# A graph layer on one core: the first half's rows gathered from the raw input and normalized in place

### What is the reference?

```python
h = jnp.maximum(_layernorm(x, axis=-1), 0.0)       # x: 3125 x 96, float32
# _L0_gnn_ref(h, ...), 103125 edges sorted by dst, 17 attributes each:
a = jax.nn.relu(edge_attr @ W1.T + b1)
w = a @ W2.T + b2
msg = w * h[src]
agg = jax.ops.segment_sum(msg, dst, num_segments=3125)
out = x + jax.nn.relu(h @ Ws.T + bs + agg @ Wn.T + bn)
```

### What does the change do?

GpSimd gathers the sixteen tiles of the very first half from `x` itself instead of `h_rows`, as soon as their indices are there, and only then waits for the store of h. VectorE takes the statistics of the gathered rows block by block (`raw_statistics`, ahead of the block's message), ScalarE takes the square root and normalizes the four tiles in place with relu (`raw_normalize`, after the block's relu), and the message waits for that. GpSimd normalizes no column of h any more: VectorE has 13 of the 25 instead of 12, ScalarE 12 instead of 10. ScalarE issues the load of the first indices, and clears the aggregate `aggT`, which GpSimd did.

```diff
-SHARES = [(5, 3, 1), (3, 4, 1), (4, 3, 1)]
+SHARES = [(5, 4), (4, 4), (4, 4)]
...
-                sp.dma_start(idx_sb[k][:, :], src[h]).then_inc(idx_in[k], 16)
+                if not (known(u) and h == 0):
+                    sp.dma_start(idx_sb[k][:, :], src[h]).then_inc(idx_in[k], 16)
...
-            pool.memset(aggT[:, :], 0.0).then_inc(agg_zero, 1)
-
-            def gather(u, k, tiles):
+
+            def gather(u, k, tiles, rows=h_dram):
                 pool.wait_ge(idx_in[k], 16 * u + 16)
                 wait_count(pool, msg_done, HALF * (2 * u + k - 1))
                 pool.nop(nofuse=True)
                 for j in range(tiles):
                     pool.indirect_dma_start(
-                        g_sb[k][:, j, :], None, h_dram[:, :],
+                        g_sb[k][:, j, :], None, rows[:, :],
                         bass.IndirectOffsetOnAxis(ap=idx_sb[k][:, j:j + 1], axis=0)
                     ).then_inc(gathered[HALF * k + j // BLOCK], 16)
 
 
-            pool.wait_ge(scale_done, 1)
-            for q, (c0, c1) in enumerate(CHUNKS):
-                p0 = c1 - SHARES[q][2]
-                for c in range(p0, c1):
-                    last = nc.gpsimd.tensor_scalar(tmp_n[:, c, :], x_sb[:, c, :], stat[:, 1, c:c + 1],
-                                                   stat[:, 3, c:c + 1], ALU.subtract, ALU.mult)
-                last.then_inc(p_step, 1)
-                pool.wait_ge(p_step, q + 1)
-                nc.gpsimd.tensor_scalar(h_sb[:, p0:c1, :], tmp_n[:, p0:c1, :], 0.0, None,
-                                        ALU.max).then_inc(h_pool, 1)
+            gather(0, 0, HTILES, rows=x)
             pool.wait_ge(h_out, 32 * len(CHUNKS))
-            gather(0, 0, HTILES)
             gather(0, 1, HTILES - PEG[1])
...
-            act.wait_ge(eps_set, 1)
+            act.dma_start(idx_sb[0][:, :], src[0]).then_inc(idx_in[0], 16)
+            act.wait_ge(eps_set, 2)
             a.activation(eps[:, 1:2], eps[:, 0:1], ACT.Sqrt)
+            a.copy(aggT[:, :], eps[0:D, 2:3].broadcast_to([D, AGGW])).then_inc(agg_zero, 1)
...
+            def raw_normalize(q):
+
+                tiles = slice(q * BLOCK, (q + 1) * BLOCK)
+                act.wait_ge(raw_var, q + 1)
+                a.activation(raw_stat[:, 5, tiles], raw_stat[:, 4, tiles], ACT.Sqrt, bias=eps[:, 0:1],
+                             scale=1.0 / D).then_inc(raw_std, 1)
+                act.wait_ge(raw_shift, q + 1)
+                for j in range(q * BLOCK, (q + 1) * BLOCK):
+                    last = a.activation(g_sb[0][:, j, :], g_sb[0][:, j, :], ACT.Relu, bias=raw_stat[:, 0, j:j + 1],
+                                        scale=raw_stat[:, 3, j:j + 1])
+                last.then_inc(raw_done, 1)
+
...
                 relu(u, s)
+                if known(u) and u == 0 and s < HALF:
+                    raw_normalize(s)
...
+            v.memset(eps[:, 2:3], 0.0).then_inc(eps_set, 1)
...
+            def raw_statistics(q):
+
+                tiles = slice(q * BLOCK, (q + 1) * BLOCK)
+                dve.wait_ge(gathered[q], landed(0, q))
+                for j in range(q * BLOCK, (q + 1) * BLOCK):
+                    last = v.bn_stats(raw_stats[:, j, :], g_sb[0][:, j, :])
+                last.then_inc(raw_step, 1)
+                dve.wait_ge(raw_step, 3 * q + 1)
+                mean_e, mean_o = raw_stats[:, tiles, 1], raw_stats[:, tiles, 4]
+                v.tensor_tensor(raw_stat[:, 0, tiles], mean_e, mean_o, ALU.add)
+                v.tensor_tensor(raw_stat[:, 1, tiles], mean_e, mean_o, ALU.subtract).then_inc(raw_step, 1)
+                dve.wait_ge(raw_step, 3 * q + 2)
+                v.tensor_tensor(raw_stat[:, 2, tiles], raw_stats[:, tiles, 2], raw_stats[:, tiles, 5], ALU.add)
+                v.tensor_tensor(raw_stat[:, 3, tiles], raw_stat[:, 1, tiles], raw_stat[:, 1, tiles],
+                                ALU.mult).then_inc(raw_step, 1)
+                dve.wait_ge(raw_step, 3 * q + 3)
+                v.scalar_tensor_tensor(raw_stat[:, 4, tiles], raw_stat[:, 3, tiles], D / 4.0, raw_stat[:, 2, tiles],
+                                       ALU.mult, ALU.add).then_inc(raw_var, 1)
+                v.tensor_scalar(raw_stat[:, 1, tiles], raw_stat[:, 0, tiles], 0.5, None, ALU.mult).then_inc(raw_mean, 1)
+                dve.wait_ge(raw_mean, q + 1)
+                dve.wait_ge(raw_std, q + 1)
+                v.reciprocal(raw_stat[:, 3, tiles], raw_stat[:, 5, tiles]).then_inc(raw_scale, 1)
+                dve.wait_ge(raw_scale, q + 1)
+                v.scalar_tensor_tensor(raw_stat[:, 0, tiles], raw_stat[:, 1, tiles], -1.0, raw_stat[:, 3, tiles],
+                                       ALU.mult, ALU.mult).then_inc(raw_shift, 1)
+
             def message(u, s):
                 b, k, q = UNIT * u + s, s // HALF, s % HALF
                 dve.wait_ge(l2_done, b + 1)
                 dve.wait_ge(gathered[s], landed(u, s))
+                if known(u) and b < HALF:
+                    dve.wait_ge(raw_done, b + 1)
...
                 if before:
+                    if known(pu) and UNIT * pu + ps < HALF:
+                        raw_statistics(ps)
                     message(pu, ps)
```

More of the change, by code:

```diff
@@ L136, in gnn_layer @@
         ones = sb("ones", [P, P])
-        eps = sb("eps", [P, 2])
+        eps = sb("eps", [P, 3])
+        raw_stats = sb("raw_stats", [P, HTILES, 6])
+        raw_stat = sb("raw_stat", [P, 6, HTILES])
         idx_sb = [sb(f"idx{k}", [P, HTILES], i32) for k in range(2)]
@@ L166, in gnn_layer @@
         w_in, dst_in, h_out, stored = (sem(n) for n in ("w_in", "dst_in", "h_out", "stored"))
-        v_step, p_step = sem("v_step"), sem("p_step")
+        v_step = sem("v_step")
         ones_set, iota_set, agg_zero, const_rows, idents = (
@@ L173, in gnn_layer @@
         whi_done, wr_done, wmid_done, w1_ready = (sem(n) for n in ("whi_done", "wr_done", "wmid_done", "w1_ready"))
-        h_dve, h_act, h_pool = (sem(n) for n in ("h_dve", "h_act", "h_pool"))
+        h_dve, h_act = sem("h_dve"), sem("h_act")
+        raw_step, raw_var, raw_mean, raw_std, raw_scale, raw_shift, raw_done = (
+            sem("raw_" + n) for n in ("step", "var", "mean", "std", "scale", "shift", "done"))
         base_read, own_rows, eps_set = sem("base_read"), sem("own_rows"), sem("eps_set")
@@ L267, in _ @@
             for q, (c0, c1) in enumerate(CHUNKS):
-                for part in (h_dve, h_act, h_pool):
+                for part in (h_dve, h_act):
                     sp.wait_ge(part, q + 1)
@@ L355, in _ @@
             act.wait_ge(shift_done, 1)
-            for (c0, c1), (dve_cols, act_cols, _) in zip(CHUNKS, SHARES):
+            for (c0, c1), (dve_cols, act_cols) in zip(CHUNKS, SHARES):
                 for c in range(c0 + dve_cols, c0 + dve_cols + act_cols):
@@ L417, in _ @@
                     act.wait_ge(h_dve, len(CHUNKS))
-                    act.wait_ge(h_pool, len(CHUNKS))
                     a.copy(h_part[:, :, 0], h_sb[:, :, :]).then_inc(hhi_done, 1)
@@ L647, in _ @@
                                    ALU.mult).then_inc(shift_done, 1)
-            for (c0, _), (dve_cols, _, _) in zip(CHUNKS, SHARES):
+            for (c0, _), (dve_cols, _) in zip(CHUNKS, SHARES):
                 c1 = c0 + dve_cols
@@ L807, in _ @@
                     dve.wait_ge(h_act, len(CHUNKS))
-                    dve.wait_ge(h_pool, len(CHUNKS))
                     v.tensor_tensor(tmp_n[:, :, :], h_sb[:, :, :], h_part[:, :, 0], ALU.subtract).then_inc(hr_done, 1)
```

### Where does the old version spend its time?

One profiled execution on the slowest core, in us unless ns is written; L12 is line 12 of the kernel. 1 busy time (PEld: TensorE's weight loads), 2 busy tenths in 40 slices (PEclk: granted clock), 3 DMA queues, 4 the chain that ended last, 5 costly groups with the idle time before them and its releaser, 6 DMA issues.

```text
span 884.8 us, 24916 instructions
## 1 busy us (share of the span) xinstructions
PE 838.6 (95%) x8048; PEld 754.7 (85%) x8048; DVE 558.1 (63%) x2235; ACT 315.3 (36%) x530; POOL 645.7 (73%) x674
## 2 busy tenths in 40 slices
PE   0589999999999999999999999999999999999997
PEld 0478888889889898889889889888888888888897
DVE  6666666666666666566666666665666666666651
ACT  3624333333343333333334333333343343333330
POOL 4877777777777777777777777777777777777750
PEclk9889999999999999999999999999999999999997
DMA  5223232232222232232232222222322222322211
GB/s 158 48 54 72 53 67 58 55 69 55 54 70 55 54 71 53 55 69 55 54 70 53 55 69 55 60 64 53 67 58 53 68 56 53 71 53 55 55 33 55
DMA packets 44689, 53.90 MB, mean 61 GB/s; under 512 B 19851, under 2 KB 33254, under 8 KB 44676
## 3 DMA queue, kind: packets, MB, share of 16 engines
q0 software_dynamic: 21088, 32.43, 18.8%
q1 hardware_dynamic: 23588, 21.31, 7.8%
HBM read 51.29 MB, written 2.40 MB: 61 GB/s over the span
## 4 chain that ended last, share of the span: by engine, by line
PE 91%; POOL 3%; issue 2%; DVE 1%; DMA 1%; SPq 0%; DVEq 0%; ACT 0%; POOLq 0%
PE ps_g L519 52%; PE ps_l L492 17%; PE ps_ag L504 10%; PE ps_t L477 5%; PE ps_l L485 5%; POOL gathered L306 3%; PE ps_l L606 1%; DMA x_sb<-x_in 1%; PE ps_g L606 1%; DVE pick L707 1%; DMA h_rows<-h_sb 0%; PE ps_l L468 0%; POOL tmp_n L316 0%; PE ps_g L468 0%; POOL h_sb L320 0%
## 5 line engine op out<-in xcount | busy, mean ns | idle before, releaser
L306 POOL DMA_INDIRECT gathered<-h_rows,idx x659 | 637.3, 967 | 205.2 <-issue 194.4
L519 PE MATMUL ps_g<-h_part,pick 125*128 125x288 bf16 x3675 | 681.6, 286 | 8.0 <-DVE gathered L726 1.8
L519 PEld LDWEIGHTS ps_g<-h_part,pick 125*128 125x128 bf16 x3675 | 353.8, 115 | 42.8 <-DVE gathered L726 18.8
L718 DVE TENSOR_TENSOR msg<-ps_l,gathered 128x384 f32<-128x384 f32 x202 | 112.7, 558 | 293.3 <-PE ps_l L492 288.3
L492 PE MATMUL ps_l<-w_sb,relu 97*128 97x96 f32 x1616 | 287.7, 261 | 0.0
L492 PEld LDWEIGHTS ps_l<-w_sb,relu 97*128 97x128 f32 x1616 | 266.1, 191 | 21.7
L381 ACT COPY stackT<-ps_t 122x512 bf16<-122x512 bf16 x202 | 118.3, 586 | 438.8 <-PE ps_t L477 435.8
L707 DVE TENSOR_SCALAR pick<-srcx 125x384 bf16<-125x384 f16 x1250 | 261.2, 277 | 0.4
L504 PEld LDWEIGHTS ps_ag<-hot,msg 128*96 128x96 f32 x1616 | 228.9, 163 | 20.4 <-issue 0.5
L504 PE MATMUL ps_ag<-hot,msg 128*96 128x32 f32 x1616 | 223.1, 220 | 0.5 <-DVE aggT L746 0.5
L387 ACT ACTIVATE relu<-ps_l 96x512 f32<-96x512 f32 x202 | 120.6, 597 | 3.1 <-PE ps_l L485 3.1
(11 more groups left out here) (73 smaller groups left out, 121.6 us busy)
## 6 DMA issues: line engine op xcount, KB each, us to landing
gathered<-h_rows,idx POOLq DMA_INDIRECT x659, 2.5
srcb<-src_rows SPq DMA_DIRECT2D x50, 187.5 KB
nat<-attr_half SPq DMA_DIRECT2D x51, 136.0 KB
out_rows<-h_sb SPq DMA_DIRECT2D x5, 234.4 KB
idx<-src_half SPq DMA_DIRECT2D x51, 8.0 KB
x_sb<-x_in SPq DMA_DIRECT2D x2, 336.0 KB
h_rows<-h_sb SPq DMA_DIRECT2D x2, 336.0 KB
dst_sb<-dst_tiles SPq DMA_DIRECT2D x1, 408.0 KB, 5.2
```

The costliest lines, as they stand in the source:

```text
L306: pool.indirect_dma_start(g_sb[k][:, j, :], None, h_dram[:, :], bass.IndirectOffsetOnAxis(ap=idx_sb[k][:, j:j + 1], axis=0)).then_inc(gath ...
L519: last = mm(ps[:, 0:NPARTS * D], pick[k][:, c, at * TILE:(at + 1) * TILE], h_part[:, c].rearrange("p n f -> p (n f)"), start=(c == 0), sto ...
L718: v.tensor_tensor(msg[s % 2][:, :, :], ps_l2[s % 2][:, 0:BLOCK * D].rearrange("p (j f) -> p j f", j=BLOCK), g_sb[k][:, q * BLOCK:(q + 1) * ...
```

### How long did it take before?

| | |
|---|---|
| median of 3 executions | 886.69 us (886.64 to 889.01) |
| the profiled execution, its own time | 886.7 us |
| its span in the profile | 884.8 us |
| TensorE busy | 838.6 us (95% of the span) |
| TensorE weight load busy | 754.7 us (85%) |
| VectorE busy | 558.1 us (63%) |
| ScalarE busy | 315.3 us (36%) |
| GpSimd busy | 645.7 us (73%) |
| chain that ended last | PE 91%, POOL 3%, issue 2%, DVE 1%, DMA 1% |

### What did the forecast say?

TensorE was taken to bound the kernel past the start (91% of the chain of waits). Terms 8.0 + 2.0 + 0.5 - 3.6 put L812 6.9 us later, not made up afterwards: 893.5 us, range 889 to 898.

### Did it help?

Slower: a run takes 1.3% more time than it did.

The changed kernel takes 898.45 us (median of 4 executions, 895.14 to 899.69) against 887.04 us: a ratio of 1.0126, 95% interval 1.0098 to 1.0153. It is slower by 11.4 us; the forecast was 893.5, range 889 to 898. The profiled execution of the changed kernel took 897.82 us with a span of 896.0 us, 11.2 more than the span before.

A forecast was written before the change was run, and what follows sets the result against it.

The forecast's parts named there:

- the early gathers: First 45 us: gathers started near 5 us remove the third message's 3.60 us idle wait; no later effect was booked.
- the price of one hand-over: Between statistics and message of each first-half block: 0.7 us statistics, 1.9 to the shift, 1.5 normalizations; 4.0 us, nothing overlapped.
- The sum at the last split of h: End of VectorE's last split of h (L812): 8.0 + 2.0 + 0.5 - 3.6 = 6.9 us later.
- The wait for the gather: Third message, begun at 40.04 us after 3.60 us idle because its rows were gathered late; its removal gains 3.6 us.
- The hand-overs: First four blocks: second and third cost 8.0 us in full, the first about 2, a slipped evacuation 0.5, the fourth hidden.
- an evacuation: On ScalarE near 34.79 us: one that slips ahead of the second cast of h adds 0.5 us.
- the step that what is lost at the split is the whole loss: After L812: TensorE cannot make up the 6.9 us afterwards, and nothing further was added.
- its strongest rival: Normalization runs in VectorE's waits for TensorE, 3.6 us gained, later turns spared about 1 us; about 882 us; faster: 0.10.
- the one that the forecast itself had put at nothing: Fourth block's hand-over: hidden behind TensorE, which VectorE waits for there anyhow, so no added time.
- The chances: Whole kernel: 0.10 faster, 0.12 within 0.3%, 0.78 slower.

### Why was the prediction wrong?

The direction and the place were right, and the time fell just outside the range: 898.45 us against 893.5, with 889 to 898. The step that failed is the one on the early gathers: they were booked as a gain of 3.6 us at the start and at nothing afterwards. By themselves they gained 0.2 us there, and in all they made the kernel about 3.4 us slower.

The main cause of the slowdown is the hand-over that the change puts in front of each of the first four messages. VectorE takes statistics, ScalarE the root, VectorE the reciprocal and the shift, ScalarE the activations, and the message waits for the last; all of it stands in program order on both engines. With this work taken out the kernel took 888.97 us instead of 898.45; set against the kernel before of the same runs (ratios 1.0032 and 1.0126) that is 8.3 us. The forecast worked the price of one hand-over out of the normalization of x, as 4.0 us; the trace shows 3.99, 3.99 and 4.05 us. That step held. With the activations left in and only the statistics, root, reciprocal and shift taken out, the kernel took 890.22 us (ratio 1.0043): it is the chain that costs, not ScalarE's added work.

The sum at the last split of h, the point that TensorE's fourth turn waits for, was forecast as 6.9 us and measured as 7.7 (44.91 to 52.60 us). That it came so near is luck in part, since two of its terms were off and nearly cancelled:

- The wait for the gather, which the change removes, was put in as a gain of 3.6 us. Without the work on the rows the split ended at 43.86 us, only 1.05 earlier than before. Behind the gather stood the next releaser: the message then waited 1.50 us for TensorE's second layer, whose eight products took 1.86 us at half the granted clock instead of 1.03, and the message ahead of it came 0.88 us later besides (35.12 against 34.24 us). With the work on the rows left out and the first gathers put back behind the store of h the split ended at 44.07 us, so the early gathers themselves gained 0.2 us there.
- The hand-overs were put in with 10.5 us (two in full, 2.0 for the first, 0.5 for an evacuation). Against the kernel without them the split ended 8.74 us later, since part of them now covers the wait for TensorE just named.

What failed behind the sum is the step that what is lost at the split is the whole loss. That it is carried to the end is right; with the split alone made 7.1 us later the kernel before took 0.84% more, 7.5 us (4.9 to 10.1). But in the changed kernel 3.8 us came on top behind the sixth message (7.41 us later there, 11.25 at the first output). The forecast had GpSimd's early gathers at nothing in that part, and its strongest rival had them at a gain of about 1 us. The runs show them as a loss: with the work on the rows left out and the early gathers kept the kernel took 1.0032 of the time before (1.0014 to 1.0050), with the first gathers put back behind the store of h as well 0.9994 (0.9978 to 1.0010), though the split ended at nearly the same point. So the slowdown of 11.2 us by these ratios is made up of 8.3 for the work on the rows, 3.4 for the early gathers and -0.5, within the noise, for the rest.

All kernels run sort by GpSimd's place. The split is later by what one profile of each shows, the time by the ratio of the medians; each ratio is sure to about 0.2 or 0.3%, some 2 us:

| kernel | first gather of unit 1 behind the start of the fourth message | halves with the wait at the picks | split later by | time longer by |
|---|---|---|---|---|
| the changed kernel | 1.31 us | 47 of 47 | 7.7 us | 11.2 us |
| without the work on the rows | 1.31 | 47 | -1.1 | 2.8 |
| with the activations alone | 1.31 | 47 | -0.2 | 3.8 |
| with GpSimd held back by two blocks in unit 1 | 12.58 | 38 | 7.3 | 7.5 |
| the kernel before with a later split | 9.55 | 37 | 7.1 | 7.5 |
| the first gathers put back behind the store, no work on the rows | 13.29 | 36 | -0.8 | -0.5 |

Where GpSimd starts unit 1 right behind the fourth message, the time is 3.5 to 4.0 us longer than the split accounts for; where it starts later (13.28 us in the kernel before, with 36 waits), 0.2 to 0.4 us.

- About 2 us arise in the 47 halves in the middle. VectorE's last picks of a half, which TensorE waits for, took 1.48 us instead of 1.27 in a half compared row by row, and TensorE's weight load then waited 0.26 us. The changed kernel has such a wait in 47 halves of 47, 12.2 us in all, against 36 halves and 9.8 us in the kernel before. With one wait added that holds GpSimd back by two blocks in unit 1, and nothing else, the changed kernel went to 38 waits and 894.47 us (ratio 1.0085 against 1.0126, intervals overlapping). So GpSimd's place against the blocks sets the count, which the runs show; how much of the time goes with it is less sure, since the profiled execution of the kernel held back lost 1.3 us in the halves, against 1.9 in the changed kernel. That a pick is late because it meets a gather's descriptors being written is argued from the rows, not shown by a run: a single pick took 252 ns in the median and up to 479, but 254 and up to 481 in the kernel before, so only the halves in which the long ones come last differ. The Trainium skill, "SBUF — State Buffer", section "SBUF: two separate sides", says that GpSimd and a VectorE instruction in a two-port mode, or one with two inputs in SBUF against a GpSimd operation that reads SBUF, lock each other out of a shared pair of ports for a whole instruction. The stretched picks agree with it if they run in such a mode, which no run shows. A gather of 2.67 us (usually 0.94) beside VectorE's first subtraction of the split, which has two inputs in SBUF, agrees if reading its indices counts as reading SBUF; the kernel before has two such gathers, of 2.96 and 3.25 us, beside its two subtractions.
- 1.8 us arise in the last 20 products of TensorE ahead of the aggregate's, which took 4.20 us at half the granted clock instead of 2.40 at the full one. The profiles of the other kernels have 2.40 (twice), 3.08, 4.36 and 4.50 us there, with early and with late gathers, so no part of the change is shown to cause it; it stays open what sets the moment at which the clock falls.

How much of the difference between 893.5 and 898.45 us is the clock at the end, and how much the picks, is known for the profiled execution alone; executions of the changed kernel lie 4.6 us apart, the fastest (895.14 us) at a mean granted clock of 0.979, the other three at 0.974 or 0.975.

The strongest way to the other side, that the normalization would run in gaps in which VectorE waits for TensorE, came true for one block of the four only, the one that the forecast itself had put at nothing: ahead of the fourth message VectorE still waited 1.94 us for TensorE after its statistics. The chances (0.78 slower) named the outcome.

### What carries over to other kernels?

A wait for a late transfer is worth only what lies between it and the next releaser: look for that one before the wait is booked as a gain. Work that goes back and forth between two engines which keep their program order cost its whole length here, 4 us for 1.8 us on ScalarE, 0.7 us of statistics and a row of tiny operations, though both engines are idle for much of the span; taken from rows of the same chain elsewhere in the kernel it could be priced to a tenth of a microsecond. An engine that is off the path and starts earlier can shift against the others for the rest of the run: here a wait of about a quarter of a microsecond came in 47 rounds instead of 36, in a part of the kernel that the change does not touch.

### What did the runs show of the hardware that was not expected?

VectorE's dependent operations on 4 columns cost nearly as much as on 25: from the end of the statistics to the end of the shift the first chain on gathered rows took 1.55 us (27.91 to 29.46 us) in the changed kernel, against 1.90 us in the normalization of x. A sixth of the columns saved less than a fifth of the time; by these two rows the number of dependent steps counts for more than the columns.

An activation over 96 elements took 0.385 us (four in 1.54). The Trainium skill, "ScalarE: Activation LUTs", section "Rules for kernel authors", budgets about 0.3 us an activation and 0.83 ns an element, which would make an estimate of 0.38 us; the trace agrees.

TensorE's second layer in the second and third turns of the changed kernel ran at half the granted clock, behind a stretch with long gaps: TensorE was busy for 2.40 of the 6 us from 30 to 36 us, where the granted clock was 0.71, and it was 0.50 from 36 to 44. In the kernel before TensorE was busy for 4.05 of the same 6 us at 1.00, and the clock was 0.84 from 36 to 40. The eight products of a turn took 1.86 us (from 36.67 us) in the changed kernel and 1.03 us (from 35.80 us) in the kernel before. The Trainium skill, "TensorE: Matmul & The Clock Gate", Part 1, has the clock at 2.4 GHz or at half of it after idle stretches; the eight products with 1.03 and 1.86 us agree with the two levels.
